# Attention in key steps: the weighing in two halves of 256 queries, with the maximum products between scores and halves

## What was changed

The weighing of a key step is cut into two calls of 256 queries each. A key step was: maximum product, scores of the first pair, maximum product, scores of the second pair, maximum product, weighing, maximum product. It becomes: maximum product, scores of the first pair, maximum product, first half of the weighing, maximum product, scores of the second pair, maximum product, second half. The waits stand before the first half, and the signal behind the second. The ranks of the router stand before the second pair of scores.

```diff
-            def weigh(u, kt, slot):
-
-                if kt == 0:
-                    pe.wait_ge(s["ctx_ready"], u + 1)
-                for pr in range(2):
-                    pe.wait_ge(exp_done[pr], u * KT + kt + 2)
+            def weigh(u, kt, slot, part):
+
+                if part == 0:
+                    if kt == 0:
+                        pe.wait_ge(s["ctx_ready"], u + 1)
+                    for pr in range(2):
+                        pe.wait_ge(exp_done[pr], u * KT + kt + 2)
+                cols = slice(part * HALF // 2, (part + 1) * HALF // 2)
                 for h in range(GH):
-                    ins = nc.tensor.matmul(acc[32 * h:32 * h + VW, :], v_grp[slot][:, kt, h, :],
-                                           probs[:, kt % 2, h, :], start=(kt == 0), stop=(kt == KT - 1),
+                    ins = nc.tensor.matmul(acc[32 * h:32 * h + VW, cols], v_grp[slot][:, kt, h, :],
+                                           probs[:, kt % 2, h, cols], start=(kt == 0 and part == 0), stop=(kt == KT - 1),
                                            skip_group_check=True)
-                ins.then_inc(s["pv_done"], 1)
+                if part == 1:
+                    ins.then_inc(s["pv_done"], 1)
...
+                        def weigh_before(part):
+                            if kt == 1 and half == 0 and part == 0:
+                                pe.wait_ge(v_ready[slot], m + 1)
+                            if kt > 0:
+                                weigh(u, kt - 1, slot, part)
+                            elif not (opening and uu == 0):
+                                weigh(u - 1, KT - 1, (uu - 1) // 2 % 2, part)
+
                         scores(u, kt, 0, slot, half)
                         max_blocks(block_plan[kt][1:2])
-                        scores(u, kt, 1, slot, half)
+                        weigh_before(0)
+                        max_blocks(block_plan[kt][2:3])
                         if kt == 1 and epi and not (first and uu == 0):
                             epi_ranks(e - 1, (uu - 1) % 4, misc, e)
-                        max_blocks(block_plan[kt][2:3])
-                        if kt == 1 and half == 0:
-                            pe.wait_ge(v_ready[slot], m + 1)
-                        if kt > 0:
-                            weigh(u, kt - 1, slot)
-                        elif not (opening and uu == 0):
-                            weigh(u - 1, KT - 1, (uu - 1) // 2 % 2)
+                        scores(u, kt, 1, slot, half)
                         max_blocks(block_plan[kt][3:])
+                        weigh_before(1)
...
-            weigh(4 * MACROS - 1, KT - 1, 1)
+            for part in range(2):
+                weigh(4 * MACROS - 1, KT - 1, 1, part)
```

## The program it belongs to

```python
q = split_heads(_tlin(x, w_q, s_q, b_q))
k = split_heads(_tlin(x, w_k, s_k, b_k))
v = split_heads(_tlin(x, w_v, s_v, b_v))
scores = jnp.einsum('bhqd,bhkd->bhqk', q, k) / jnp.sqrt(jnp.float32(HEAD))
attn = jax.nn.softmax(scores, axis=-1)
ctx = jnp.einsum('bhqk,bhkd->bhqd', attn, v)
...
```

## Baseline

| what | value |
|---|---|
| time, median of 3 | 1220.01 us (1218.61 to 1220.87) |
| profiled execution, its own time | 1219.33 us |
| span of the profile | 1217.5 us |
| TensorE (PE) busy | 1070.6 us, 88% |
| VectorE (DVE) busy | 914.6 us, 75% |
| ScalarE (ACT) busy | 691.4 us, 57% |
| chain that ended last | PE 79%, DVE 9% |
| of it, maximum products, weighing, scores | 22%, 20%, 15% |
| of it, reduction of the maxima (DVE) | 6% |
| 200 to 300 us: PE busy, granted clock | 96.96 us, 1.00 |

### Its profile

How to read it: one execution, slowest core, us unless ns; L and a number is a source line. 1 busy time by engine, 2 the same in 40 slices (tenths; PEclk the granted TensorE clock), 3 DMA queues, 4 the chain that set the end, 5 groups by cost and what they waited for, 6 DMA issues and landing times.

```text
span 1217.5 us, 24639 instructions
## 1 busy us (share of the span) xinstructions
PE 1070.6 (88%) x6468; PEld 475.7 (39%) x6469; DVE 914.6 (75%) x2499; ACT 691.4 (57%) x1069; POOL 356.3 (29%) x755
## 2 busy tenths in 40 slices
PE   3589999999999999899999989999984399999970
PEld 1022222222333333233332222232233399999960
DVE  3578888888888889688888868888737366666656
ACT  1016666666666766566666656666762255555534
POOL 5001101011333433233332222332235233333335
PEclk8559999999999999899999989999985599999985
DMA  4740111102012011101202010110020344444436
GB/s 117 173 157 1 40 37 40 40 12 65 6 45 77 13 45 40 44 5 44 70 11 44 7 44 7 42 46 8 18 67 13 108 154 158 160 156 162 157 119 174
DMA packets 65444, 83.02 MB, mean 68 GB/s; under 512 B 11984, under 2 KB 46544, under 8 KB 64208
## 3 DMA queue, kind: packets, MB, share of 16 engines
q1 hardware_dynamic: 59424, 72.39, 20.8%
q0 software_dynamic: 4496, 9.52, 2.4%
q10 hardware_dynamic: 1440, 0.14, 0.1%
HBM read 39.31 MB, written 18.43 MB: 47 GB/s over the span
## 4 chain that ended last, share of the span: by engine, by line
PE 79%; DVE 9%; issue 3%; DMA 3%; SPq 2%; POOL 2%; ACT 0%; POOLq 0%; DVEq 0%; ACTq 0%
PE block_ps L412 22%; PE acc L437 20%; PE score L426 15%; PE score L594 10%; DVE block_max L802 6%; PE block_ps L602 3%; PE acc L602 2%; PE misc L445 1%; PE misc L403 1%; DMA k_mem<-k_dram 1%; POOL sum_scale L1310 1%; DMA ctx_all<-in_xT 1%; PE misc L454 0%; PE misc L419 0%; PE misc L404 0%
## 5 line engine op out<-in xcount | busy, mean ns | idle before, releaser
L802 DVE TENSOR_REDUCE block_max<-block_ps 128x1 f32<-128x512 f32 x1024 | 664.6, 683 | 141.4 <-PE block_ps L412 129.4
L695 ACT ACTIVATE probs<-score 128x1024 f32<-128x1024 f32 x512 | 502.4, 1022 | 302.4 <-PE score L426 301.9
L412 PE MATMUL block_ps<-k_mem,q_mem 72*128 72x512 bf16 x1024 | 392.5, 400 | 46.9 <-DMA k_mem<-k_dram 23.4
L426 PE MATMUL score<-q_mem,k_mem 75*128 75x512 bf16 x1024 | 308.3, 383 | 0.3 <-ACT probs L695 0.2
L437 PE MATMUL acc<-probs,v_grp 128*9 128x512 f32 x2048 | 272.0, 603 | 0.4 <-ACT probs L695 0.4
L412 PEld LDWEIGHTS block_ps<-k_mem,q_mem 72*128 72x128 bf16 x1024 | 95.6, 99 | 448.4 <-DVE block_max L802 406.6
L426 PEld LDWEIGHTS score<-q_mem,k_mem 75*128 75x128 bf16 x1024 | 100.8, 99 | 81.1 <-ACT probs L695 6.5
L594 PE MATMUL score<-xT_s,k_mem 128*128 128x128 f32 x960 | 122.3, 279 | 4.2 <-DVE xT_s L1045 2.0
L594 PEld LDWEIGHTS score<-xT_s,k_mem 128*128 128x128 f32 x960 | 114.8, 195 | 7.0 <-ACT k_mem L723 6.3
L1295 POOL DMA_INDIRECT y_disp<-y_s,dest_s x72 | 68.6, 953 | 156.8 <-DVE y_s L1064 132.3
L728 ACT ACTIVATE probs<-score,k_mem 128x128 f32<-128x128 f32 x192 | 54.7, 368 | 71.1 <-PE score L594 71.1
(11 more groups left out here) (243 smaller groups left out, 901.6 us busy)
## 6 DMA issues: line engine op xcount, KB each, us to landing
k_mem<-wb SPq DMA_DIRECT2D x48, 324.0 KB
q_mem<-q_dram SPq DMA_DIRECT2D x32, 288.0 KB
k_mem<-k_dram SPq DMA_DIRECT2D x48, 192.0 KB
q_mem<-wb SPq DMA_DIRECT2D x24, 324.0 KB
x_s<-x_disp SPq DMA_DIRECT2D x72, 65.0 KB
ctx_all<-y_disp SPq DMA_DIRECT2D x16, 256.0 KB, 4.1
q_dram<-parts SPq DMA_DIRECT2D x18, 128.0 KB, 2.4
k_dram<-parts SPq DMA_DIRECT2D x18, 128.0 KB, 2.3
```

The source lines that it names most:

```text
L412: nc.tensor.matmul(block_ps[n][:, :], q_rows[slot][0:ROWS, half, q:q + P], k_rows[slot][0:ROWS, h, n * HALF:(n + 1) * HALF], start=True, s ...
L426: ins = nc.tensor.matmul(score[pr][:, hh, :], k_rows[slot][:, h, kt * P:(kt + 1) * P], q_rows[slot][:, half, h * HALF:(h + 1) * HALF], sta ...
L695: nc.scalar.activation(probs[:, kt % 2, 2 * pr:2 * pr + 2, :], score[pr][:, :, :], ACT.Exp, scale=SCALE).then_inc(exp_done[pr], 1)
L802: nc.vector.tensor_reduce(block_max[:, odd, i % 2, i // 2:i // 2 + 1], block_ps[i % 2][:, :], AX.X, ALU.max).then_inc(s["max_done"], 1)
```

## Timing with the edit

The changed kernel takes 1.11 times as long as the kernel before, 95% interval 1.1073 to 1.1127: 1353.8 us against 1219.6 us. (Its four runs lie at 1353.3, 1354.3, 1375.0 and 1375.2 us with mean granted clocks of 0.844, 0.845, 0.826 and 0.827; the ratio and the profile are of the first two.) The forecast was 1244 us, 1218 to 1268: the direction was right, the size was not.

The account below looks back on a forecast made before the run. TensorE was taken to bound the attention, partly held up by VectorE's reduction. Switching of 54 us, less 35 of waits, plus 5 at unit boundaries made 24 us slower: 1244 us, range 1218 to 1268.

Parts of the forecast that it names:

- The waits for VectorE's reduction go (35 us): Evenly spaced maximum products end TensorE's waits: 64 key steps x 0.25 and 192 x 0.10 give 35 us off the path.
- Each half pays the switching of 0.21 us again (54 us): On TensorE, 0.09 us before and 0.12 us within a weighing, paid again per half: 256 x 0.21 = 54 us added.
- The sum at full clock, 24 us slower: Whole kernel: 54 us of switching, less 35 of waits, plus 5 at unit boundaries: 24 us slower; slower given 0.70.
- The 5 us in it for the copy of the accumulator between two units: At unit boundaries the second half ends later, leaving ScalarE about 0.9 us to copy the accumulator out: 5 us added, estimated.
- The way to the other side, 0.21 us not paid per half: Second half's small weights load in shadow: split costs 13 us, waits give back 35, about 1198 us; faster given 0.23.

## Afterwards

### Why the prediction was wrong in size, though not in direction

**Main cause.** The kernel lost 135 us of span (1352.6 against 1217.5 us), and most of it because TensorE spent 273 us of the attention at the lower of its two clock levels, 1.2 GHz, where it had spent 25 us before. At that level a key step (the scores of 128 keys, four maximum products and one weighing) takes 5.59 us in place of 3.05, so the 248 us more cost 113 us; the rest, some 23 us, is what the change costs at full clock. It was tested from the other side: the changed kernel with its float32 projections and transposes repeated, more work in all, spent 40 us at the lower level and took 1284.4 us in place of 1353.8.

**Why the clock stayed low.** It begins the attention low and falls at the same kind of place in both kernels, a standstill of 2.4 to 3.4 us at the edge of a macro step. What changed is how soon it returns. Each of the 20 rises in the attention, in seven traces, came inside an unbroken piece of float32 matrices of 1.6 to 5.0 us or within 2.1 us of its end. The whole weighing is such a piece, 1.83 us in each key step, and the clock was back in about 10 us. The halves are 0.98 us each with bf16 products between them, and then only a half with other float32 work behind it (a projection or transposes) makes such a piece. With both halves side by side, where the whole weighing had stood, the kernel took 1220.5 us, as before (ratio 1.0001); with one maximum product between them, 1311 to 1358 us. A rival, that a long run of wide bf16 matrices brings the clock back, fell: runs of 16 or 17 products, 7 us at half clock, were followed by up to 305 us more at that level. A piece does not do it each time, three of twelve did in the changed kernel, and why one does and another does not stays open. What in a float32 piece the clock answers to (the passes, the 128 rows where the bf16 products have 72, the four column groups at once) was not tried either.

**Point by point.**

- *The waits for VectorE's reduction go (35 us).* Right in kind: the reduction fell from 6% to 1% of the chain, and the wait of 0.30 us was gone in a step without normalisation work (transposes, projections and routing of tokens whose attention is finished). By the unit times in the third point and 0.21 us of switching a step they gave back some 27 us and not 35, an estimate.
- *Each half pays the switching of 0.21 us again (54 us).* Right for halves that stand apart: 0.31 us behind the product ahead, then 0.55 us for 256 queries. It is no cost of the split itself, since two halves side by side hold the engine 0.98 us like the whole.
- *The sum at full clock, 24 us slower.* About right. A unit of eight key steps without normalisation work went from 25.37 to 25.30 us, one with it from 25.67 to 26.82 (distance of two units' projections). Of the 24 units with it about 20 ran at full clock (an estimate: the low stretches of 61 and 111 us hold not quite four units of 47.5 us), which makes 23 us. The 5 us in it for the copy of the accumulator between two units was too much: the profile shows 1.1 us of waits of the weighings in all, from 100 to 1030 us. With the 113 us of the clock that is 136, and the span grew by 135.
- *The step that failed.* The sum priced every key step at full clock, as the stretches that its rows came from had it, 1.00. In the changed kernel 273 us of the attention ran at 0.50, 248 more than before, and cost 113 us that the sum lacks. That the new order could change how long the clock stays low after a fall was no term of it, nor a rival; the upper bound of 1268 us had no room for it.
- *The way to the other side, 0.21 us not paid per half.* This is what the halves do side by side, but there the order is the old one, and the time is that of before; with the halves apart it did not come true.

The Trainium skill, "TensorE: Matmul & The Clock Gate", section "What's actually happening", says that the gate has two states and that activity releases the throttle. The two levels agree with the rows here, 0.50 and 1.00. Being busy was not enough, though: in the changed kernel TensorE was 100% busy by its records from 84 to 185 us at 0.50, and with maximum products added to that kernel a run of 17 over 7 us did not raise it; there the measurement decides.

The Trainium skill, "TensorEngine Tiling (Array Packing)", section "Key Properties", says that changing the tiling mode drains the engine. The trace fits this: about 0.21 us for each weighing, packed in four column groups, that stands alone between full-width products, and none between two halves side by side. That the 0.21 us is the drain was not tested apart.

### What to carry to other kernels

Before a piece of dense float32 work is cut up to fill gaps, see in the profile's clock row where the granted clock falls and what stands ahead of each return; the piece may be what brings the clock back. A term that is right at full clock is worth little if the change moves the time at half clock: price a step at both levels (here 3.05 and 5.59 us) and name the return of the clock as a rival. And a busy share of 100% does not tell the clock: here it went with 0.50 as well as 1.00.

### What the runs showed of the hardware that was not expected

In the changed kernel TensorE was busy by its records without a break for 97 us (88 to 185 us) and stayed at 0.50. Seventeen bf16 products of 72 rows by 512 columns, back to back, did not end it, while a float32 piece of 1.6 to 5.0 us stood at or just ahead of each of the 20 returns in the attention. Such pieces are not enough by themselves: in the kernel before, behind the attention, four of 2.9 to 5.5 us at half clock, with standstills of 1.2 to 2.5 us between them, brought no return for 42 us and more. Nor does a fall need a long standstill: with the new order and the weighing whole, one fall came behind a standstill of 1.64 us, while one of 1.69 us had none. Adding float32 work to the changed kernel made it 69 us shorter. And four runs of one program, the changed kernel with runs of 16 products added, differ by as much as 142 us (1290 to 1433), with mean granted clocks of 0.907 to 0.808.
